# Adaptive layer norm, windowed attention and feed-forward on one core: the first layer norm taken from an input loaded channels first

## The edit

The input is also handed over channels first (`x_t`) and loaded as `xt` by transfers. The first layer norm's mean and inverse deviation of each token are found by DVE (LN1, now slot 7) and Pool (slot 8); Pool puts the inverse deviation and its product with the mean into four columns, DVE transposes them in 32x32 blocks (Y, slot 10), four transfers write them to DRAM and one spreads them to all partitions. DVE applies them in four products and differences of 128x512 (Z0 to Z3, slots 20 to 23), and ACT scales and shifts the result into `ht` (M0, M1, slots 27 and 29). The transposes T1a and T1b on PE, their copies out of PSUM by ACT and the normalization X1 on DVE are gone. `DENSE` has 14 items instead of 16, so `share_out` gives a new spread over the slots: before, QK2 ended in slot 20, T2a stood in slot 22 and QK3 began in slot 23; now the last atom of QK2, T2a and the first two atoms of QK3 stand in slot 23. Before, QK3 ended in slot 25, and slot 26 held transposes, T2b and the first atom of V2; now slot 26 holds transposes, the last two atoms of QK3 and T2b, and V2 begins in slot 27.

```diff
-         ("T1a", 1, 44), ("UP", 4, 43), ("T1b", 1, 44)]
+         ("UP", 4, 43)]
...
-                     *((RELU_AT[j], f"U{j}") for j in range(8)))
+                     *((RELU_AT[j], f"U{j}") for j in range(8)), *((27 + 2 * h, f"M{h}") for h in range(2)))
...
-                     (END["OP1"] + 5, "X2"), (END["OP1"] + 7, "LN1"), (END["T2b"] + 1, "X1"),
+                     (END["OP1"] + 5, "X2"), (7, "LN1"), (10, "Y"), *((20 + j, f"Z{j}") for j in range(4)),
...
-                      (END["OP1"] + 3, "LN2"), (END["OP1"] + 8, "LN1"))
+                      (END["OP1"] + 3, "LN2"), (8, "LN1"))
...
+                sp.wait_ge(ht_ready, staged)
+                sp.dma_start(xt[:, :, :], x_t[bass.ds(ahead2, 1), :, :, :].rearrange("c p k n -> p (c k) n")).then_inc(xt_loaded, 16)
...
+                sp.wait_ge(scaled, turned)
+                for b in range(4):
+                    sp.dma_start(scr_s[:, b * DH:(b + 1) * DH], scale2t[b * DH:b * DH + 4, :]).then_inc(scale_out, 16)
+                sp.wait_ge(scale_out, chained)
+                row = scr_s.rearrange("v p -> (v p)").rearrange("(o n) -> o n", o=1)
+                sp.dma_start(spread[:, :, :].rearrange("p v n -> p (v n)"), row.to_broadcast([P, 2 * CH])).then_inc(spread_in, 16)
...
+            def deviations(s):
+
+                wait_apart(pool, (ln_pool, norm_val((s, 2), LN_POOL, LN_POOL)))
+                pool.tensor_copy(scale2[:, 0:2], rs[:, 6, :])
+                pool.tensor_tensor(scale2[:, 2:4], mv[:, :, 0], rs[:, 6, :], ALU.mult).then_inc(scaling, 1)
...
+                elif name[0] == "M":
+                    half, d_col = int(name[1]), act.snap(s.d_col())
+                    wait_apart(act, (z_done, s.n(4, 3 + half)))
+                    for kd in range(2 * half, 2 * half + 2):
+                        ins = act.activation(ht[:, s.k, kd, :], xt[:, kd, :], ACT.Identity,
+                                             bias=modt[:, SA, kd, bass.ds(d_col, 1)], scale=modt[:, CA, kd, bass.ds(d_col, 1)])
+                    if half:
+                        ins.then_inc(ht_ready, 1)
...
-                elif name == "X1":
-                    normalized((s, 3), xin[:, s.k, :, :], s.ready("T2b"))
+                    part = xt[:, 2 * half:2 * half + 2, :]
+                    dve.tensor_tensor(part, part, spread[:, which, :].unsqueeze(1).to_broadcast([P, 2, CH]),
+                                      (ALU.mult, ALU.subtract)[which]).then_inc(z_done, 1)
+                elif name == "Y":
+                    wait_apart(dve, (scaling, s.n(1, 1)))
+                    dve.transpose(scale2t[:, :], scale2[:, :]).then_inc(scaled, 1)
...
                     if name == "QK0":
-                        pe.wait_ge(*s.taken("T1b", 1))
+                        pe.wait_ge(ht_ready, s.n(1, 0) + CREDIT_H)
```

More of the change, by code:

```diff
@@ L85, with attention_block @@
 PER_TURN = len(TURNS)
-CREDIT_T, CREDIT_O, CREDIT_RR, CREDIT_PV, CREDIT_SEL, CREDIT_PACK, CREDIT_ADD, CREDIT_G = 1, 1, 1, 1, 1, 1, 2, 16
+CREDIT_T, CREDIT_O, CREDIT_RR, CREDIT_PV, CREDIT_SEL, CREDIT_PACK, CREDIT_ADD, CREDIT_G, CREDIT_H = 1, 1, 1, 1, 1, 1, 2, 16, 1
 LN_DVE, LN_POOL = 8, 12
-def attention_block(nc, x, w_qkv_t, w_out_t, win, bin_, w1, b1, w2, b2, wout, bout, c_t, wmod, out):
+def attention_block(nc, x, x_t, w_qkv_t, w_out_t, win, bin_, w1, b1, w2, b2, wout, bout, c_t, wmod, out):
     NB, S, D = x.shape
@@ L139, in attention_block @@
         tmp = sb("tmp", [P, 2, D])
+        xt = sb("xt", [P, KD, CH])
+        scale2 = sb("scale2", [P, DH])
+        scale2t = sb("scale2t", [P, DH])
+        spread = sb("spread", [P, 2, CH])
         xn = sb("xn", [P, 2, D])
@@ L169, in attention_block @@
         cs = sb("cs", [P, 4, KD * NB])
+        scr_s = nc.dram_tensor("scr_s", (4, P), F32)
         scr_g = nc.dram_tensor("scr_g", (NB, 2, D), F32)
@@ L188, in attention_block @@
         keys_moved, prefix_moved = sem("keys_moved"), sem("prefix_moved")
+        xt_loaded, scale_out, spread_in = sem("xt_loaded"), sem("scale_out"), sem("spread_in")
+        scaling, scaled, z_done, ht_ready = sem("scaling"), sem("scaled"), sem("z_done"), sem("ht_ready")
         ln_dve, ln_pool, xn_ready = sem("ln_dve"), sem("ln_pool"), sem("xn_ready")
@@ L299, in attention_block @@
         W_LOADS = 14
-        CONST = 19
+        CONST = 20
         ZEROED = CONST + 2
@@ L358, in step @@
                 scored = value(s.n(GROUPS, 1))
-                normalized = value(s.n(4, 2))
+                normalized = value(s.n(2, 4))
+                staged, turned, chained = value(s.n(1, 0) + CREDIT_H), value(s.n(1, 1)), value(s.n(64, 64))
+                ahead2 = sp.snap((s.p * 2 + (s.k + 2)) % NC)
                 rows2 = sp.snap((s.p * 2 + (s.k + 2)) % NC * CH)
@@ L400, in _ @@
             sp.wait_ge(keys_moved, 16 * NC)
+            sp.wait_ge(xt_loaded, 16 * NC)
+            sp.wait_ge(spread_in, 16 * NC)
             sp.wait_ge(prefix_moved, 16 * NB)
@@ L440, in _ @@
             pool.memset(st[:, :], 0.0).then_inc(const_done, 1)
-            assert n[0] + 5 == CONST, n[0]
+            pool.memset(scale2[:, :], 0.0).then_inc(const_done, 1)
+            assert n[0] + 6 == CONST, n[0]
             def norm(ln):
@@ L502, in step @@
                         if name in ("LN1", "LN2"):
-                            norm((s, 3 if name == "LN1" else 2))
+                            norm((s, 2 if name == "LN1" else 3))
+                            if name == "LN1":
+                                deviations(s)
                         elif name[0] == "K":
@@ L577, in job @@
             def job(s, name):
-                if name in ("T1a", "T1b", "T2a", "T2b"):
-                    d_col, o_col = act.snap(s.d_col()), act.snap(s.o_col())
+                if name in ("T2a", "T2b"):
+                    o_col = act.snap(s.o_col())
                     bk = s.item(name)[0]
                     wait_apart(act, s.ready(name))
[L582 to L585, removed]
+                    modulate(d_bank[bk], h2t, "ab".index(name[2]), SB_, CB_, o_col, dense_free[bk])
+                elif name[0] == "M":
[6 more added lines that the diff above has]
+                        ins.then_inc(ht_ready, 1)
                 elif name in ("V1", "V2"):
@@ L727, in _ @@
             chained(dve.memset(rrep[:, :, :], 1.0))
-            for i, (s_, v) in enumerate(((pt_free, CREDIT_T), (o_ready, CREDIT_O), (rr_ready, CREDIT_RR), (pv_ready, CREDIT_PV))):
+            for i, (s_, v) in enumerate(((pt_free, CREDIT_T), (o_ready, CREDIT_O), (rr_ready, CREDIT_RR), (pv_ready, CREDIT_PV),
+                                        (ht_ready, CREDIT_H))):
                 dve.memset(sums[:, 0, i:i + 1], 0.0).then_inc(s_, v)
@@ L806, in job @@
                     dve.wait_ge(x_loaded[s.k], s.base(16) + 32)
-                    stats_of((s, 3), xin[:, s.k, :, :])
+                    stats_of((s, 2), xin[:, s.k, :, :])
                 elif name == "LN2":
                     dve.wait_ge(add_done, s.n(4, SUMS.index("OP1") + 1 + CREDIT_ADD))
-                    stats_of((s, 2), x2[:, o_par, :, :])
-                elif name == "X1":
-                    normalized((s, 3), xin[:, s.k, :, :], s.ready("T2b"))
+                    stats_of((s, 3), x2[:, o_par, :, :])
+                elif name[0] == "Z":
+                    which, half = divmod(int(name[1]), 2)
+                    if which == 0:
+                        dve.wait_ge(xt_loaded, s.n(16, 16))
+                        dve.wait_ge(spread_in, s.n(16, 16))
+                    else:
+                        dve.wait_ge(z_done, s.n(4, 1 + half))
+                    part = xt[:, 2 * half:2 * half + 2, :]
[4 more added lines that the diff above has]
+                    dve.transpose(scale2t[:, :], scale2[:, :]).then_inc(scaled, 1)
                 elif name == "X2":
-                    normalized((s, 2), x2[:, o_par, :, :], s.ready("OP1"))
+                    normalized((s, 3), x2[:, o_par, :, :], s.ready("OP1"))
                 elif name in SUMS:
@@ L1037, in dense @@
                     elif name[0] == "T":
-                        pe.wait_ge(xn_ready, s.n(4, 6 if name[1] == "2" else 8))
+                        pe.wait_ge(xn_ready, s.n(2, 6))
                     elif name == "DN0":
@@ L1085, in _ @@
                 elif name in ("T2a", "T2b"):
-                    pe.wait_ge(xn_ready, last.n(4, 6))
+                    pe.wait_ge(xn_ready, last.n(2, 6))
                 elif name == "UP":
@@ L1110 @@
     from concourse.bass_utils import run_bass_kernel_spmd
+    x = np.asarray(L0_attn_x)
     arrays = {
-        "x": np.ascontiguousarray(L0_attn_x),
+        "x": np.ascontiguousarray(x),
+        "x_t": np.ascontiguousarray(x.reshape(-1, 2 * P, x.shape[-1] // P, P).transpose(0, 3, 2, 1)),
         "w_qkv_t": np.ascontiguousarray(np.asarray(L0_attn_w_qkv).T),
```

## The computation

```python
def _layernorm(x, axis=-1, eps=1e-05):
    m = jnp.mean(x, axis=axis, keepdims=True)
    v = jnp.var(x, axis=axis, keepdims=True)
    return (x - m) / jnp.sqrt(v + eps)
...
    mod = (_silu(L0_c) @ L0_wmod).reshape(L0_c.shape[0], 6, 1, -1)
    sa, ca, ga, sb, cb, gb = (mod[:, 0], mod[:, 1], mod[:, 2], mod[:, 3], mod[:, 4], mod[:, 5])
...
    h = _layernorm(x, axis=-1) * (1 + ca) + sa
    x = x + ga * _L0_attn_ref(h, L0_attn_w_qkv, L0_attn_w_out)
    h = _layernorm(x, axis=-1) * (1 + cb) + sb
    x = x + gb * _L0_ffn_ref(h, ...)
```

## The kernel as it stood

| what | us |
|---|---|
| time before, median of 3 (3994.99 to 4005.92) | 3996.33 |
| time of the profiled execution | 3997.03 |
| its span | 3995.2 |
| PE matmul busy | 3745.4 (94%) |
| DVE busy | 2342.6 (59%) |
| ACT busy | 2432.2 (61%) |
| Pool busy | 1466.9 (37%) |
| granted TensorE clock | 0.991 |
| PE waits for a query copy of ACT (`qt`) | 69.9 in 64 waits |
| PE waits with new scores for row maxima of DVE (`negm`) | 59.8 in 66 waits |
| PE waits with transposes for exponentials of ACT (`probs`) | 42.3 in 65 waits |
| one DVE product 128x512 of a PSUM and an SBUF operand, mean | 0.689 |
| one DVE multiply-add 128x256 of two SBUF operands, mean | 0.625 |
| both DVE passes of a normalization (`xn`), 128x512 each, mean of one | 0.604 to 0.617 |

### One profiled run, no edit

One profiled execution on the slowest core, in us unless ns is written; L12 is line 12 of the kernel. 1 busy time (PEld: TensorE's weight loads), 2 busy tenths in 40 slices (PEclk: granted clock), 3 DMA queues, 4 the chain that ended last, 5 costly groups with the idle time before them and its releaser, 6 DMA issues.

```text
span 3995.2 us, 128731 instructions
## 1 busy us (share of the span) xinstructions
PE 3745.4 (94%) x45177; PEld 2455.0 (61%) x45177; DVE 2342.6 (59%) x7641; ACT 2432.2 (61%) x6842; POOL 1466.9 (37%) x4039
## 2 busy tenths in 40 slices
PE   8999999999999999999999999999999999999997
PEld 6666656666666666656656666666666666566664
DVE  4655655565565665656656555655656655565564
ACT  2666656666666666666666566665666666566564
POOL 3343433333333333333433333333333334334342
PEclk9999999999999999999999999999999999999998
DMA  4111111101111111101011111111111011111110
GB/s 148 44 33 34 44 40 34 45 34 34 51 34 34 38 34 45 37 31 44 34 40 44 34 34 50 34 34 45 33 40 44 31 37 34 43 41 34 34 44 22
DMA packets 103441, 162.03 MB, mean 41 GB/s; under 512 B 14081, under 2 KB 46849, under 8 KB 102738
## 3 DMA queue, kind: packets, MB, share of 16 engines
q1 hardware_dynamic: 102738, 153.05, 11.3%
HBM read 84.31 MB, written 34.64 MB: 30 GB/s over the span
## 4 chain that ended last, share of the span: by engine, by line
PE 80%; issue 9%; DVE 6%; ACT 4%; DVEq 0%; POOL 0%; ACTq 0%; DMA 0%; POOLq 0%; SPq 0%
PE d_bank L906 15%; PE d_bank L910 12%; PE pt_bank L990 11%; PE d_bank L914 11%; PE s_bank L938 9%; PE pv_bank L1019 8%; PE d_bank L917 3%; PE d_bank L924 3%; PE d_bank L899 3%; PE pv_bank L1022 2%; ACT probs L549 2%; DVE acc L789 2%; PE pt_bank L1000 1%; PE pt_bank L998 1%; ACT h2t L527 1%
## 5 line engine op out<-in xcount | busy, mean ns | idle before, releaser
L612 ACT ACTIVATE pts<-pt_bank 128x512 f32<-128x512 f32 (+1 forms) x1024 | 595.3, 581 | 1248.6 <-PE pt_bank L990 1226.3
L906 PE MATMUL d_bank<-ht,wqkv 128*128 128x256 f32 x4160 | 1047.6, 385 | 71.2 <-ACT qt L537 69.9
L549 ACT ACTIVATE probs<-probs,negm 128x272 f32<-128x272 f32 (+1 forms) x2050 | 1035.7, 507 | 38.7 <-DVE negm L756 37.0
L482 POOL TENSOR_SCALAR_AFFINE_SELECT pts<-pts 128x256 f32<-128x256 f32 x896 | 366.0, 408 | 1874.4 <-ACT pts L612 1874.4
L906 PEld LDWEIGHTS d_bank<-ht,wqkv 128*128 128x128 f32 x4160 | 741.8, 191 | 291.6 <-issue 122.4
L738 DVE COPY_PREDICATED s_bank<-beyond,s_bank 128x512 f32<-128x512 int8 x448 | 311.8, 696 | 954.5 <-PE s_bank L938 954.1
L756 DVE CUSTOM_DVE_ANT_0 probs<-s_bank,mask_none 128x272 f32<-128x272 f32 x1664 | 684.1, 434 | 78.7 <-issue 21.8
L990 PE MATMUL pt_bank<-ident,probs 128*128 128x128 f32 x3968 | 624.2, 279 | 75.7 <-ACT probs L549 42.3
L990 PEld LDWEIGHTS pt_bank<-ident,probs 128*128 128x128 f32 x3968 | 460.5, 141 | 359.1 <-issue 295.7
L484 POOL TENSOR_SCALAR_AFFINE_SELECT pts<-pts 128x256 f32<-128x256 f32 x1024 | 433.5, 423 | 282.0 <-ACT pts L612 282.0
L910 PE MATMUL d_bank<-wqkv,ht 128*128 128x512 f32 x1032 | 524.8, 611 | 0.8
(11 more groups left out here) (100 smaller groups left out, 3800.8 us busy)
## 6 DMA issues: line engine op xcount, KB each, us to landing
xin<-in_x SPq DMA_DIRECT2D x66, 512.0 KB, 4.4
x<-in_x SPq DMA_DIRECT2D x66, 512.0 KB, 3.6
out<-x SPq DMA_DIRECT2D x66, 512.0 KB, 2.8
kw<-kw SPq DMA_DIRECT2D x64, 512.0 KB, 3.5
gab<-scr_g SPq DMA_DIRECT2D x8, 512.0 KB, 4.9
wqkv<-in_w_qkv_t SPq DMA_DIRECT2D x1, 3072.0 KB, 19.5
wo<-in_wmod SPq DMA_DIRECT2D x1, 1024.0 KB, 5.7
x<-in_wmod SPq DMA_DIRECT2D x1, 1024.0 KB, 7.8
```

Source lines behind the costliest of these rows:

```text
L482: pool.affine_select(out=pair[:, :, FAR, :], in_=pair[:, :, DIAG, :], compare_op=ALU.is_ge, fill=0.0, base=-1, pattern=[[0, 2], [-1, P]], ...
L549: act.activation(probs[:, h, lo:KEPT], probs[:, h, lo:KEPT], ACT.Exp, scale=-1.0, bias=negm[:, tile, h:h + 1], accum_out=sums[:, tile, h:h ...
L612: act.activation(pts[:, h:h + 2, lo:3, :], pt_bank[:, :].rearrange("p (a b n) -> p a b n", a=2, b=2)[:, :, lo - 1:2, :], ACT.Copy).then_in ...
L906: return pe.matmul(bk[:, gi * CH:(gi + 1) * CH], wqkv[:, k, col:col + P], ht[:, par, k, :], start=k == 0, stop=k == KD - 1)
```

## On the chip

The edit cost 2.7% of the run time.

The changed kernel takes 4104.93 us (median of 4, 4103.77 to 4110.55), the kernel before 3998.35 us beside it: ratio 1.0267, 95% interval 1.0249 to 1.0285. It is 106.6 us slower, 1.67 us in each of 64 steps.

A forecast was written before the change was run, and what follows sets the result against it. The prediction took PE, 94% busy, to bound the kernel. Its terms, -0.9, -0.7, +1.3 and +0.1 us, summed to -0.2 us a step, about -15 us in 64 steps, giving 3980 us, range 3930 to 4030.

The forecast's parts named there:

- Two groups of transposes: On PE, two groups of four transposes leave each step: 0.44 us per group, about 56 us in 64 steps.
- The bank waits: PE ahead of QK3 (1 to 2 us) and at QK3, T2b, V2 (some 0.5 us): +1.3 us a step.
- Taking LN1 out of slot 21: On DVE, should remove PE's 1.00 us wait for exponentials; entered as -0.7 us a step.
- LN1 in slot 7: On DVE behind eight multiply-adds, nearly fills 3.39 us idle; next scores up to 0.3 us late, +0.1 a step.
- Z0 to Z3, 0.7 to 1.1 us each, just fit: Four DVE passes replace two of 0.6 us; with LN1 gone from there they just fit.
- The transfers land in time: The transfers have ten slots, about 19 us, and should land in time.
- The forecast's own worst case: On PE, both bank waits in full, about 2 us, exponential wait staying elsewhere: 0.6 us lost a step, 4035 us.
- The main sum: Per step -0.9 transposes, -0.7 exponentials, +1.3 bank waits, +0.1 late scores: -0.2 us, about -15 us in 64 steps.

## Afterwards

### Why the prediction was wrong

The main cause is where the other work went. With two items fewer, the program that spreads the dense work put the last atom of QK2, the short T2a and QK3 into one slot, and likewise QK3, T2b and V2 close together. Two PSUM banks are used in turn, so the third item needs the bank of the first, and PE stood still until ACT had copied it: in the timeline of one step, 1.47 us more ahead of QK3 and 0.53 ahead of V2. With only these items put back into their old slots the changed kernel took 3991.03 us instead of 4104.93, 113.9 less, and with the whole old spread 3926.45 us, 71.4 under the kernel before. The new layer norm is a gain; its side effect on the spread is 178.5 us.

Point by point:

- *Two groups of transposes are about 56 us and the whole direct gain.* Nearly: with the old spread the kernel gains 71.4 us, of which PE's busy time is 58.3 (3745.4 to 3687.1); the rest is fewer waits.
- *The bank waits cost 1.3 us a step.* Mechanism right, size wrong. The prediction gave 1 to 2 us and 0.5 us for the two places and put 1.3 into its sum, less than the least that it had named. From start to start they cost 2.0 us in that timeline, and PE's idle time in the two places is 117.8 us, 1.84 a step. It had the reason too, ACT held behind an exponential: with the two copies moved ahead of exponentials in ACT's list, the waits fell from 117.8 to 36.9 us and the kernel took 4045.91 us.
- *Taking LN1 out of slot 21 removes the wait for exponentials, -0.7 us a step.* This step failed twice. First, LN1 was the smaller part of that wait. With all dense work in its old places and LN1 gone from there, the waits for exponentials were 33.8 us and not 42.3: 0.13 us a step gained in place of 0.7. What stays is ACT's own work, an evacuation, an exponential, two copies of T2a and the next exponential without a gap; in the kernel before, ACT had waited there for DVE for 0.38 of PE's 1.00 us. Second, in the new spread these waits rose to 71.0 us, most of them in slot 20. The prediction looked at the spread only from QK2 on. OP1's end moved from slot 14 to 15 as well, and LN2 and X2 are placed by it: LN2 now stands behind fresh scores, where it holds up the row maxima, and no longer ahead of them. With OP1, DN1 and V1 back, and LN2 and X2 with them, the wait is 12.3 us and the kernel takes 4050.97 us, 54.0 us less.
- *LN1 in slot 7 makes the scores up to 0.3 us late.* No such loss shows in the timeline of a step: DVE is done 1.82 us before the next scores come.
- *Z0 to Z3, 0.7 to 1.1 us each, just fit.* They take 0.70 us each and fit: cut to an eighth of their width they gave 14.4 us.
- *The transfers land in time.* They do, some 14 us ahead of their use in the timeline of a step.

The forecast's own worst case, both bank waits in full and the wait for exponentials in another place, is what happened. It was priced at 0.6 us a step and 4035 us, but its terms make -0.9 + 2 + 0.1 = 1.2 us and some 4073 us. With the 0.7 us that this case gives up still taken off, 0.5 us would come out, near what was written. (The main sum has a smaller slip: 64 times -0.2 is -13 us, not -15.) What no term had is the new wait for exponentials that OP1 to X2 bring, 0.84 us a step by what putting them back saved (54.0 / 64). From the runs, the two parts of the spread by what putting each back alone saved: -1.12 us a step for the new layer norm (71.4 / 64), +1.78 for QK2 to V2 (113.9 / 64), +0.84 for OP1 to X2, +0.17 left over (10.6 / 64), together 1.67.

### What to carry to other kernels

When work is taken out of a schedule that a program spreads, the new places of everything else are part of the change: list for each item that moved what waits for its buffer, what stands between, and which jobs on other engines hang on its slot. Where two buffers are used in turn, the item between two users of one buffer must last as long as the emptying engine needs to reach and finish its copy, and that engine's own list decides when it reaches it. Before a wait is counted as a gain, see how much of it hangs on what is removed: here the engine in between had waited 0.38 of 1.00 us for it. Try the removal with the old places first, then the new spread by itself.

### What the runs showed of the hardware

A wait can cost more than its length. In the kernel before with only QK2 to V2 moved, PE stood idle for 2.30 us ahead of QK3; in the five us from 2110 on the granted clock was 0.67, between its two levels of 2.4 and 1.2 GHz, and six matmuls that take 1.46 us in the changed kernel took 2.76. Over that run the mean granted clock was 0.973, against 0.991 in the kernel before. If the shortfall is time at the lower level, that is 5.4% of 4237.8 us against 1.8% of 3995.2, 229 against 72 us, and half of the difference, some 78 us, is lost; an estimate from these means.

The fall does not come each time: in another step of the same run with 2.21 us idle the clock stayed at 1.00 throughout. All 64 waits ahead of QK3 in that run are 2.21 to 2.71 us long, and at 45 of them a fall to the lower level begins within 1.5 us of QK3's start. In the changed kernel that is so at 3 of the 8 waits of 2.09 us and at none of the 56 of 1.30 to 1.39 us, and its mean clock kept 0.991.

The Trainium skill, "TensorE: Matmul & The Clock Gate", section "What's actually happening", has it that "the default state is throttled, and activity releases the throttle". The 0.67 behind an idle stretch agrees with that.
